# Feed-forward stage: value and output products of both batches in different tiles of the matmul engine, token ranks ahead of the first down products

## The edit

The value products of batch 0 and batch 1 now write to partitions 0 to 8 and 32 to 40 of PSUM, each in columns 0 to 255, and alternate. Their copy to SBUF becomes two instructions of 9 x 256 in place of one of 9 x 512, and `u_c` and `wo_ext` hold the second batch's rows at partitions 32 to 40. The output products read those rows, and each batch writes to a bank of its own, where before each half of the positions had one. The ranks move ahead of the down products of batch 0. Once, at the start, one more small weight load, product and copy fill the second set of rows of `wo_ext`.

```diff
--- before.py
+++ after.py
@@ -169,7 +169,7 @@
         c2qkv_w = sb("c2qkv_w", [C, 3, DC])
         c2o_w = sb("c2o_w", [128, C])
         heads_sum_w = sb("heads_sum_w", [128, DC + 1])
-        wo_ext = sb("wo_ext", [DC + 1, OUT_C])
+        wo_ext = sb("wo_ext", [32 + DC + 1, OUT_C])
         gate_w = sb("gate_w", [128, KC, E])
         up_w = sb("up_w", [128, KC, SHARED])
         down_w = sb("down_w", [128, UP, T])
@@ -181,7 +181,7 @@
         v_c = step_region.carve([128, 2, 2, KC, DC + 1])
         neg_max_c = step_region.carve([128, 2, KC])
         probs_c = step_region.carve([128, 2, KC, T])
-        u_c = step_region.carve([DC + 1, 2 * T])
+        u_c = step_region.carve([32 + DC + 1, 2 * T])
         out_inv = step_region.carve([128, KC, 2])
         x2t = step_region.carve([128, KC, 2, C])
         base_sb = step_region.carve([C, 2, T])
@@ -539,8 +539,8 @@
 
             attention_steps(step)
 
-            for t, src in ((c2qkv_w[:, :, :], c2qkv), (c2o_w[:, :], c2o), (heads_sum_w[:, :], heads_sum), (wo_ext[:, :], out_init),
-                           (gate_w[:, :, :], gate), (up_w[:, :, :], up), (down_w[:, :, :], down)):
+            for t, src in ((c2qkv_w[:, :, :], c2qkv), (c2o_w[:, :], c2o), (heads_sum_w[:, :], heads_sum), (wo_ext[0:DC + 1, :], out_init),
+                           (wo_ext[32:32 + DC + 1, :], out_init), (gate_w[:, :, :], gate), (up_w[:, :, :], up), (down_w[:, :, :], down)):
                 sp.dma_start(t, src).then_inc(c_weights_in, 16)
 
 
@@ -923,13 +923,14 @@
 
             pe.wait_ge(qa32_done, 3 * B // QUAD)
             pe.wait_ge(va_copied, B // QUAD)
-            pe.wait_ge(c_weights_in, 16 * 7)
+            pe.wait_ge(c_weights_in, 16 * 8)
             pe.wait_ge(c_set, 2)
             pe.wait_ge(a_y_done, B)
             QK_C, ROWS_C, V_C, S_C, M_C, N_C = 0, 1, 2, 3, 5, 6
             PLACE_AT = E
 
-            pe.matmul(ps[0:DC + 1, N_C, 0:C], heads_sum_w[:, :], c2o_w[:, :], start=True, stop=True).then_inc(c_set, 1)
+            pe.matmul(ps[0:DC + 1, N_C, 0:C], heads_sum_w[:, :], c2o_w[:, :], start=True, stop=True)
+            pe.matmul(ps[32:32 + DC + 1, N_C, 0:C], heads_sum_w[:, :], c2o_w[:, :], start=True, stop=True).then_inc(c_set, 1)
             pe.wait_ge(c_set, 4)
 
             def project_c(n):
@@ -992,9 +993,9 @@
                 pe.wait_ge(c_v, n + 1)
                 if pair_there(n - 1):
                     pe.wait_ge(c_relu, 2 * n - 1)
-                for b in range(2):
-                    for c in range(KC):
-                        mm = pe.matmul(ps[0:DC + 1, N_C, b * T:(b + 1) * T], v_c[:, n % 2, b, c, :], probs_c[:, b, c, :],
+                for c in range(KC):
+                    for b in range(2):
+                        mm = pe.matmul(ps[32 * b:32 * b + DC + 1, N_C, 0:T], v_c[:, n % 2, b, c, :], probs_c[:, b, c, :],
                                        start=(c == 0), stop=(c == KC - 1))
                 mm.then_inc(c_pv, 1)
 
@@ -1005,8 +1006,8 @@
                     pe.wait_ge(c_relu, 2 * n)
                 for c in range(KC):
                     for b in range(2):
-                        at = b * T + c * 128
-                        mm = pe.matmul(ps[:, N_C + c, b * OUT_C:b * OUT_C + C + 1], u_c[:, at:at + 128], wo_ext[:, 0:C + 1],
+                        part = slice(32 * b, 32 * b + DC + 1)
+                        mm = pe.matmul(ps[:, N_C + b, c * OUT_C:c * OUT_C + C + 1], u_c[part, c * 128:(c + 1) * 128], wo_ext[part, 0:C + 1],
                                        start=True, stop=True)
                 mm.then_inc(c_x2mm, 1)
 
@@ -1070,9 +1071,9 @@
                 if now:
                     keyed_c(n)
                 if behind:
+                    rank_c(n - 1)
                     down_c(n - 1, 0)
                     turn_rows_c(n - 1, 1)
-                    rank_c(n - 1)
                 if now:
                     attend_c(n)
                 if behind:
@@ -1291,9 +1292,10 @@
             causal_steps(step)
 
 
-            act.wait_ge(c_weights_in, 16 * 7)
+            act.wait_ge(c_weights_in, 16 * 8)
             act.wait_ge(c_set, 3)
-            act.activation(wo_ext[:, 0:C], ps[0:DC + 1, 6, 0:C], ACT.Copy).then_inc(c_set, 1)
+            act.activation(wo_ext[0:DC + 1, 0:C], ps[0:DC + 1, 6, 0:C], ACT.Copy)
+            act.activation(wo_ext[32:32 + DC + 1, 0:C], ps[32:32 + DC + 1, 6, 0:C], ACT.Copy).then_inc(c_set, 1)
 
             def copy_rows(m, b):
                 act.wait_ge(c_rows, 2 * m + b + 1)
@@ -1341,7 +1343,8 @@
                     act.wait_ge(c_pv, n + 1)
                     if behind:
                         act.wait_ge(c_x2mm, n)
-                    act.activation(u_c[:, :], ps[0:DC + 1, 6, :], ACT.Copy).then_inc(c_u, 1)
+                    act.activation(u_c[0:DC + 1, 0:T], ps[0:DC + 1, 6, 0:T], ACT.Copy)
+                    act.activation(u_c[32:32 + DC + 1, 0:T], ps[32:32 + DC + 1, 6, 0:T], ACT.Copy).then_inc(c_u, 1)
 
             pair_steps(step)
 
@@ -1664,7 +1667,7 @@
                     dve.wait_ge(c_x2mm, n + 1)
                     if n == 0:
                         dve.wait_ge(r_in, 16 * 5)
-                    turned_out = ps[:, 6:8, 0:2 * OUT_C].rearrange("p c (b o) -> p c b o", b=2)
+                    turned_out = ps[:, 6:8, 0:2 * OUT_C].rearrange("p b (c o) -> p c b o", c=KC)
                     dve.reciprocal(out_inv[:, :, :], turned_out[:, :, :, C]).then_inc(c_inv, 1)
                     dve.wait_ge(c_inv, 2 * n + 1)
                     dve.tensor_tensor(out_inv[:, :, :], out_inv[:, :, :], query_mask_t[:, :, 2 * n:2 * n + 2], ALU.mult).then_inc(c_inv, 1)
```

## What the kernel has to compute

```python
def reference(x, cond_2048, ...):
    x = x + attn(cond(x, cond_2048, ...), ...)        # two attention layers
    x = x + ffn(cond2(x, cond_2048, ...), ...)
    return x

def cond2(x, mask, Wq, Wk, Wv, Wo):                   # x: [batch, 128, 256]
    xt = transpose(x, (0, 2, 1))
    q, k, v = xt @ Wq[1], xt @ Wk[1], xt @ Wv[1]      # head 1 alone: 8 columns each
    scores = (q @ k.T) * 8 ** -0.5
    scores = scores * hmask + (1 - hmask) * -1e30
    attn = softmax(scores, axis=2) * vmask
    out = tile(attn @ v, (1, 1, 16)) @ Wo
    return transpose(out, (0, 2, 1))

def ffn(h, gate_w, gate_bias, up, down, w1, w2):      # 2048 tokens of 256
    shared = relu2(h @ up) @ down                     # 256 -> 512 -> 256
    route_w = route(h, gate_w, gate_bias)             # 64 experts, 6 per token
    return shared + sum over experts of (relu2(h @ w1) * route_w) @ w2
```

## Where the time went without the edit

| | |
|---|---|
| median of 3 runs | 907.91 us (905.54 to 914.86) |
| the profiled execution's own time | 906.59 us |
| its span in the profile | 904.8 us |
| mean granted clock of TensorE | 0.901 of full speed |
| busy share of the span: PE, DVE, ACT, POOL | 78%, 62%, 53%, 47% |
| PE busy, 475.00 to 494.60 us | 19.60 of 19.60 us |
| PE busy, 530.20 to 549.70 us | 19.50 of 19.50 us |
| DVE, ACT, POOL busy, 530.20 to 549.70 us | 16.33, 9.72, 12.85 us |

### Profiler output for the unedited kernel

One profiled execution on the slowest core, in us unless ns is written; L12 is line 12 of the kernel. 1 busy time (PEld: TensorE's weight loads), 2 busy tenths in 40 slices (PEclk: granted clock), 3 DMA queues, 4 the chain that ended last, 5 costly groups with the idle time before them and its releaser, 6 DMA issues.

```text
span 904.8 us, 18292 instructions
## 1 busy us (share of the span) xinstructions
PE 702.5 (78%) x5255; PEld 455.8 (50%) x5255; DVE 559.8 (62%) x1571; ACT 476.5 (53%) x996; POOL 424.1 (47%) x523
## 2 busy tenths in 40 slices
PE   2788888888778879769599999960899999999400
PEld 1233333333334435434257777750788898889300
DVE  2678788887774546535237788772455565556276
ACT  2167777776666335336125433530577777777300
POOL 4434533343243245424002756675367777777400
PEclk8579999999999989889679999995799999999855
DMA  3654456444324366685323546543467776667597
GB/s 111 144 149 122 117 166 149 116 136 125 87 63 131 111 172 174 166 190 155 102 71 114 192 158 208 205 173 114 121 200 212 210 214 212 198 199 206 201 362 273
DMA packets 111848, 147.77 MB, mean 163 GB/s; under 512 B 19617, under 2 KB 97002, under 8 KB 110730
## 3 DMA queue, kind: packets, MB, share of 16 engines
q1 hardware_dynamic: 92250, 109.94, 43.1%
q0 software_dynamic: 16848, 34.44, 10.6%
q10 hardware_dynamic: 2656, 2.25, 0.7%
HBM read 95.60 MB, written 59.01 MB: 171 GB/s over the span
## 4 chain that ended last, share of the span: by engine, by line
PE 57%; DMA 16%; DVE 11%; issue 6%; SPq 3%; POOL 3%; ACT 3%; ACTq 0%; POOLq 0%; DVEq 0%
DMA step_region<-xs_d 7%; PE ps L772 7%; DVE weights_region L1432 6%; PE ps L1136 5%; PE ps L1118 5%; PE ps L707 4%; DMA step_region<-base_d 3%; PE ps L1025 3%; PE ps L1125 3%; PE ps L1053 3%; PE ps L788 3%; POOL xs_d L1888 2%; DMA step_region<-ka_parts 2%; PE ps L966 2%; PE ps L672 2%
## 5 line engine op out<-in xcount | busy, mean ns | idle before, releaser
L1901 POOL DMA_INDIRECT y_tok<-step_region x159 | 153.3, 964 | 72.0 <-issue 30.6
L1432 DVE TENSOR_REDUCE weights_region<-ps 128x2 f32<-128x512 f32 x256 | 164.1, 683 | 32.6 <-PE ps L707 32.0
L1205 ACT ACTIVATE weights_region<-ps 128x1024 f32<-128x1024 f32 x128 | 130.0, 1024 | 30.4 <-PE ps L751 29.3
L1888 POOL DMA_INDIRECT xs_d<-step_region x96 | 93.4, 973 | 95.4 <-issue 79.1
L1737 DVE COPY step_region<-ps 128x256 f32<-128x256 f32 x159 | 67.5, 425 | 100.0 <-PE ps L1125 92.3
L707 PE MATMUL ps<-weights_region 51*128 51x256 bf16 x512 | 92.8, 289 | 35.8 <-DVE weights_region L1432 20.1
L1118 PEld LDWEIGHTS ps<-weights_region,step_region 128*128 128x128 f32 x636 | 94.3, 193 | 12.5 <-issue 3.2
L1118 PE MATMUL ps<-weights_region,step_region 128*128 x636 | 99.0, 279 | 0.3 <-DVE step_region L1737 0.3
L1136 PE MATMUL ps<-weights_region,step_region 128*128 x318 | 97.1, 388 | 0.0
L1368 ACT ACTIVATE step_region<-ps,step_region 128x256 f32<-128x256 f32 x159 | 75.4, 474 | 27.3 <-PE ps L1136 26.9
L751 PE MATMUL ps<-weights_region 54*128 54x256 bf16 x512 | 86.0, 277 | 0.0
(11 more groups left out here) (226 smaller groups left out, 1381.5 us busy)
## 6 DMA issues: line engine op xcount, KB each, us to landing
step_region<-xs_d SPq DMA_DIRECT2D x159, 132.0 KB
step_region<-y_tok SPq DMA_DIRECT2D x16, 768.0 KB, 5.1
xs_d<-in_zeros SPq DMA_DIRECT2D x16, 528.0 KB, 4.0
weights_region<-in_w SPq DMA_DIRECT2D x16, 512.0 KB, 4.6
weights_region<-in_w SPq DMA_DIRECT2D x8, 1024.0 KB, 7.5
step_region<-x_d SPq DMA_DIRECT2D x16, 256.0 KB, 3.1
q_parts<-weights_region SPq DMA_DIRECT2D x24, 128.0 KB, 2.5
k_parts<-weights_region SPq DMA_DIRECT2D x24, 128.0 KB, 2.4
```

The source lines that it names most:

```text
L1205: act.activation(probs[:, u % 4, :, :, :].rearrange("p h c t -> p h (c t)"), ps[:, 2 + 2 * (u % 2):4 + 2 * (u % 2), :], ACT.Exp).then_inc( ...
L1432: dve.tensor_reduce(neg_max[:, b % 2, :, h], ps[:, h % 2, :].rearrange("p (c t) -> p c t", c=KC), AX.X, ALU.max, negate=True).then_inc(max ...
L1888: pool.indirect_dma_start(xs_d, bass.IndirectOffsetOnAxis(ap=send_to[:, k, b, j:j + 1], axis=0), x6[:, k, b, j, :], None).then_inc(c_sent[ ...
L1901: pool.indirect_dma_start(y_tok, bass.IndirectOffsetOnAxis(ap=store_to[:, k:k + 1], axis=0), y_sb[:, k, :], None).then_inc(d_out[k], 16)
```

## A guess before measuring

PE was taken to bound the changed stage, with DVE close behind. Six steps at about 0.95 us (5.7 us), the first pair (1.5) and the last label (about 1) sum to about 8.2 us, giving 899.5 us, range 896 to 904.

## Timing with the edit

| | before | after |
|---|---|---|
| median | 908.86 us (20 runs, 903.42 to 921.9) | 898.88 us (20 runs, 892.99 to 903.61) |
| span of the profiled execution | 904.8 us | 897.1 us |
| mean granted clock in it | 0.901 | 0.899 |

The account below looks back on a forecast made before the run.

Parts of the forecast that it names:

- Value products take half: Value products on PE: 1.82 us a step as eight passes one after another should halve, saving 0.91 us.
- Output products save 0.3 to 0.5 us: Output products on PE: 1.08 us a step should shrink by 0.3 to 0.5 us in two row tiles and two banks.
- The second copy on ACT: Extra copy on ACT: adds about 0.2 us, hidden behind the down products of batch 1.
- The smaller of the two gains counts, about 0.95 us a step: At the logits: PE arrives 1.2 to 1.4 us earlier, x2t about 0.95 us; the smaller gain sets the step.
- A new wait of 0.2 to 0.4 us on PE: PE ahead of the logits: it would wait 0.2 to 0.4 us a step for x2t.
- The sum of 8.2 us: Whole kernel: six full steps 5.7 us, first pair about 1.5, last label about 1; passed on unchanged by the tile stage.
- The first pair: First pair's value and output products, standing alone and at a low clock: about 1.5 us saved.
- the end of the stage: Last label comes 1 to 1.5 us earlier; POOL, waiting 1.55 us for it, can use about 1 us.
- The way to the other side: Strongest counter-case: tiles don't overlap; extra copy, rank's wait for DVE and half-clock stretches cost 1 to 2 us, giving 909.5 us.

## Afterwards

### Why the prediction was right, and where a term was off

The forecast was 899.5 us and the measured median 898.88 us. The main cause of the 10 us is that in every step the logits wait for the later of two chains, and the change shortened both. One is PE's own work from the keyed scores to the logits, the other goes over DVE, from the keyed scores by way of the ranks to `x2t`. At full clock the step fell from 17.83 to 16.75 us. Neither half does it alone: with the ranks moved alone the kernel took 908.01 us (ratio 0.9972, interval 0.994 to 1.0004), with the tiles alone 920.39 us (ratio 1.0118, interval 1.0081 to 1.0155), with both 898.88 us (ratio 0.9884).

That the two times lie 0.6 us apart is in part luck. The forecast took about 8.4 us off a median of 907.91 us, and the measured change is 10.0 us off one of 908.86 us. The outcome, 1.2% faster, is also in the class (faster by over 1%) that had been given the smaller chance, 0.36 against 0.62 for a change within 1%.

**Value products take half.** Predicted 0.91 us less from two projections that already ran together; the eight passes went from 1.82 to 0.97 us. So products in two column tiles of the array overlap almost fully. The Trainium skill says that such tiles run at once in "TensorE: Matmul & The Clock Gate", section "Part 3: Packing small matmuls — row/col tiling", where three column tiles gave 2.38 times the speed there. The trace agrees, with 1.88 times for two (1.82 / 0.97).

**Output products save 0.3 to 0.5 us.** They went from 1.08 to 0.65 us, 0.43 us less. The change gave each batch a bank of its own; the Trainium skill asks for that in "TensorEngine Tiling (Array Packing)", section "Gotcha 1: PSUM Pressure". No run here put the two row tiles on one bank, so whether the banks matter is not shown. The second copy on ACT was to add about 0.2 us, hidden; the two copies took 0.73 us in place of 0.59 us and ended 0.8 us before the output products started.

**The smaller of the two gains counts, about 0.95 us a step.** This step held in its mechanism, and it is the one that carries the result; it was 0.13 us short in size. Measured from the keyed scores to the logits, the old kernel took 10.74 us and the changed one 9.67 us. With DVE's work in that stretch cut, the changed kernel took 9.53 us, which is PE's own chain: 1.21 us less than before (0.85 and 0.43 us from the products, while moving the ranks alone made this stretch 0.09 us longer). With the ranks left behind the down products it took 10.54 us at full clock, with PE idle for 1.02 us. So PE offered 1.21 us, DVE about 0.95 us (`x2t` starts 8.93 us after the keyed scores in place of 9.87 us), and 1.07 us came of it. The excess of 0.13 us over DVE's own gain is time by which `x2t` had lain ready in the old kernel (its last write ended at 504.96 us, the logits started at 505.14 us); the prediction had read this lead and left it out of the step's gain.

**A new wait of 0.2 to 0.4 us on PE.** This term was mis-sized, and the lead that was left out is the larger part of it: PE is idle for 0.02 to 0.10 us a step, and with DVE's work cut the step is shorter by only 0.15 us. The two chains now end almost together. For the same reason the tiles of the output products, which by the prediction's smaller gain would have been worth almost nothing (0.91 us without them against DVE's 0.95 us), were worth something: with these products in one row tile the step took 17.04 us, 0.29 us more, though the total (899.24 us) doesn't show it.

**The sum of 8.2 us.** Of the six steps five give 1.08 us at full clock and the last 1.04 us (16.66 - 15.62), 6.4 us in all, where 5.7 was predicted. The first pair, from its value products to the end of its output products, took 5.14 us before and 3.97 us after, 1.2 us less where 1.5 was predicted, with different stretches at the low clock in the two executions. For the end of the stage about 1 us was predicted, from a label (the place where each row goes) on which GpSimd had waited 1.55 us. GpSimd now waits for neither of the last two labels, and from the last pair's keyed scores to the last transfer it is 38.79 us after 39.55 us, 0.8 us less: the transfers start 1.12 us sooner (9.06 us after the keyed scores in place of 10.18 us), but the 24 of them took 0.36 us longer in this execution. The sum comes to 8.4 us. The medians differ by 10.0 us, and the interval reaches down to 8.2 us; what is above the sum was not located, and one stretch at the low clock alone costs 1.7 us (a step of 19.51 us beside one of 17.83 us in the old kernel).

**The way to the other side.** The prediction named tiles that don't overlap and a few half-clock stretches, 1 to 2 us in all. The real danger was larger and lay elsewhere. With the tiles, but the ranks left late, each step opens a wait of 1.0 to 1.1 us on PE. In four of the five steps of that profile the granted clock fell at the wait or behind it, and three of them took 20.5 us in place of 17.6. With the same wait filled by products that nobody reads, the kernel took 907.18 us (ratio 1.0001). The ratios to the old kernel were 1.0118 with the tiles alone, 1.0001 with the wait filled and 0.9884 with the whole change, so the three lie about 11 us apart each, and by the intervals each of these 11 us is good to about 5 us. The first 11 us were lost with the clock, for the steps at full clock took the same time with the wait open and filled (17.62 and 17.63 us). The second 11 us came with the earlier ranks in place of the filler.

### What to carry to other kernels

Before shortening the busiest engine, find what else arrives just in time at the same point: here one chain ended 0.2 us ahead of the other, one half of the change alone bought nothing that could be told from zero, and the other half made the kernel slower. On TensorE a faster product that only opens a wait can cost more than it saves, because the clock may fall in it; look at the granted clock right behind the new wait, and if the producer can't be moved earlier, keep the old work or put other work there, which here gave the loss back and no more. Ask also which engine takes over where the chain has become shorter: here GpSimd's transfers set the last step of the stage. Judge parts of such a change by step times at full clock, since the 20 executions of the changed kernel differed by up to 10.6 us (892.99 to 903.61 us) while its steps at full clock repeat to 0.1 us.

### What was not expected of the hardware

With the tiles alone, waits of 1.10 us in steps in which PE was busy for 19.39 of 20.49 us came with a fall of the granted clock from 1.00 to 0.50, which began with the wait and lasted through the logits and about half of the up products (4 of 5 steps of the profiled execution had a stretch at 0.50, and three of them 0.83 on average over the step). The wait alone does not decide it: behind a wait of 1.02 us, one step of the same execution stayed at full clock. In the old kernel, with no idle PE in these steps, 2 of 5 steps had a shorter stretch (0.91 on average, 1.7 us longer), and in the changed one, with at most 0.10 us idle, 2 of 5 too (0.83 and 0.91). What filling the wait did is clearer: the mean granted clock of the whole profiled execution went from 0.901 to 0.884 with the tiles alone and was 0.904 with the wait filled, and over 12 executions of each the ranges, 0.877 to 0.892 and 0.893 to 0.904, do not overlap.
